# Per-batch convolution kernels from a context: token-major layer norm with transposes, rewritten with channels on the partitions

### What does this kernel compute?

```python
eh = _gelu(_ln(ctx @ hist_W + hist_b, hist_ln_g, hist_ln_b))      # 16 x 1601 x 256, exact gelu
aw = _gelu(eh @ ctx_W1 + ctx_b1) @ ctx_W2 + ctx_b2                # 16 x 1601 x 1, through 64 channels
aw = softmax(aw, axis=1)                                         # over the 1601 tokens
cc = sum(eh * aw, axis=1)                                        # 16 x 256
kp = _gelu(_ln(cc @ kg_W1 + kg_b1, kg_ln_g, kg_ln_b)) @ kg_W2 + kg_b2
kernels = softmax(kp.reshape(16, 16, 9), axis=-1)
```

### Which lines change?

The stage is written anew, with the 256 channels in two halves on partitions and the tokens along the row, in four chunks of 400 or 401 tokens per batch. The channel mean is subtracted from the weights and the bias once, so products come out centred. ScalarE adds the bias and writes them to SBUF; GpSimd squares them and adds the two halves. Four narrow products sum the squares of a batch over the partitions into one tile (32 rows per chunk), on which one root and one reciprocal are taken per batch; products with a selecting matrix spread each chunk's row over 128 partitions. VectorE multiplies by it from PSUM, and ScalarE applies scale, offset and gelu in one instruction for each half and pair of chunks. The 64-channel product takes two chunks side by side in column tiles; the last one writes its result to all partitions through a weight repeated over the columns. The weighted sum over tokens is a multiply-and-reduce on VectorE. No transposes of tiles and no maximum over partitions are left. Each engine runs 79 unrolled steps, with a chunk entering at each of the first 64. The clearing of the tap rows moves from VectorE's tail to GpSimd. Cut to its core (unchanged lines at the margins only, removed functions are those shown above):

```diff
     C4 = C // 4
-    NF = (KT + 1) // 2
-    NG = (KT + 3) // 4
+    CHUNKS = [(0, 400), (400, 400), (800, 400), (1200, 401)]
+    CW = 401
+    NCH, NPR = 4 * B, 2 * B
+    NEH = 5
...
+        sq = sc.sb("sq", [P, 2, CW])
+        total = [sc.sb(f"total{u}", [P, 4, CW]) for u in range(2)]
+        sel = sc.sb("sel", [P, P])
+        sd = sc.sb("sd", [P, CW])
+        rstd = [sc.sb(f"rstd{u}", [P, CW]) for u in range(2)]
+        eh = [sc.sb(f"eh{u}", [P, 2, S2]) for u in range(NEH)]
+        h1 = [sc.sb(f"h1{u}", [P, CW]) for u in range(2)]
+        aw = [sc.sb(f"aw{u}", [P, S2]) for u in range(2)]
+        junk = sc.sb("junk", [P, S2])
...
+        x_ps = sc.ps("x_ps", [P, 2, 512])
+        r_ps = sc.ps("r_ps", [P, 2, 512])
+        var_ps = sc.ps("var_ps", [P, 512])
+        mix_ps = sc.ps("mix_ps", [P, 512])
+        aw_ps = sc.ps("aw_ps", [P, 2, 512])
...
+        NSTEP = NCH + 15
+        def chunk(n):
+            return CHUNKS[n % 4]
+        def pair_at(i, lag):
+            return (i - lag) // 2 if (i - lag) % 2 == 0 and 0 <= (i - lag) // 2 < NPR else None
+        def batch_at(i, lag):
+            return (i - lag) // 4 if (i - lag) % 4 == 0 and 0 <= (i - lag) // 4 < B else None
 
...
+            for b in range(2, B):
+                sp.wait_ge(x_full, 2 * 4 * (b - 1))
+                sp.dma_start(ctxT[b % 2][:, :], A["ctxT"][b]).then_inc(c_loaded[b % 2], 16)
...
+            for n in range(NCH):
+                at, w = chunk(n)
+                b, k = n // 4, n % 4
+                x = eh[b % NEH][:, :, at:at + w]
+                pool.wait_ge(x_kept, 2 * n + 2)
+                if n >= 1:
+                    pool.wait_ge(added, n)
+                nc.gpsimd.tensor_tensor(sq[:, :, 0:w], x, x, ALU.mult).then_inc(squared, 1)
+                pool.wait_ge(squared, n + 1)
+                if b >= 2 and k == 0:
+                    pool.wait_ge(var_full, b - 1)
+                nc.gpsimd.tensor_tensor(total[b % 2][:, k, 0:w], sq[:, 0, 0:w], sq[:, 1, 0:w],
+                                        ALU.add).then_inc(added, 1)
+            nc.gpsimd.memset(rows0[:, :, :], 0.0).then_inc(cleared, 1)
         @block.tensor
...
+            def first_product(n):
+                at, w = chunk(n)
+                b = n // 4
+                if n == 0:
+                    pe.wait_ge(first_loaded, 16)
+                elif n == 1:
+                    pe.wait_ge(c_loaded[0], 16)
+                elif n % 4 == 0:
+                    pe.wait_ge(c_loaded[b % 2], 16 * (b // 2 + 1))
+                for c in range(2):
+                    if n >= 1:
+                        pe.wait_ge(x_kept, 2 * (n - 1) + c + 1)
+                    nc.tensor.matmul(x_ps[:, c, 0:w], hwc[:, c * P:(c + 1) * P],
+                                     ctxT[b % 2][:, at:at + w], start=True, stop=True).then_inc(x_full, 1)
+            def variance(b):
+                pe.wait_ge(added, 4 * b + 4)
+                if b >= 1:
+                    pe.wait_ge(rooted, b)
+                for k in range(4):
+                    last = nc.tensor.matmul(var_ps[32 * k:32 * k + 32, 0:CW], ones[:, 0:32], total[b % 2][:, k, :],
+                                            start=True, stop=True, tile_position=(0, 32 * k))
+                last.then_inc(var_full, 1)
+            def spread_root(m):
+                b, j = m // 2, m % 2
+                pe.wait_ge(inverse, b + 1)
+                if m >= 1:
+                    pe.wait_ge(z_done, 2 * m)
+                for side in range(2):
+                    k = 2 * j + side
+                    part = slice(32 * k, 32 * k + 32)
+                    last = nc.tensor.matmul(r_ps[:, side, 0:chunk(k)[1]], sel[part, :],
+                                            rstd[b % 2][part, 0:chunk(k)[1]], start=True, stop=True,
+                                            tile_position=(32 * k, 0))
+                last.then_inc(spread, 1)
+            def mix(m):
+                b, j = m // 2, m % 2
+                pe.wait_ge(eh_done, 2 * m + 2)
+                if m >= 1:
+                    pe.wait_ge(h1_done, m)
+                w = chunk(2 * j + 1)[1]
+                for c in range(2):
+                    for side in range(2):
+                        at = chunk(2 * j + side)[0]
+                        last = nc.tensor.matmul(mix_ps[64 * side:64 * side + 64, 0:w], w1[:, c, :],
+                                                eh[b % NEH][:, c, at:at + w], start=(c == 0), stop=(c == 1),
+                                                tile_position=(0, 64 * side))
                 last.then_inc(mixed, 1)
+            def weigh(m):
+                pe.wait_ge(h1_done, m + 1)
+                if m >= 1:
+                    pe.wait_ge(aw_kept, 2 * m)
+                for side in range(2):
+                    w = chunk(2 * m + side)[1]
+                    half = slice(64 * side, 64 * side + 64)
+                    last = nc.tensor.matmul(aw_ps[:, side, 0:w], w2rep[half, :], h1[m % 2][half, 0:w],
+                                            start=True, stop=True, tile_position=(64 * side, 0))
+                last.then_inc(weighed, 1)
...
+            for i in range(NSTEP):
+                if i < NCH:
+                    first_product(i)
+                if pair_at(i, 8) is not None:
+                    spread_root(pair_at(i, 8))
+                if pair_at(i, 10) is not None:
+                    mix(pair_at(i, 10))
+                if pair_at(i, 11) is not None:
+                    weigh(pair_at(i, 11))
+                if batch_at(i, 5) is not None:
+                    variance(batch_at(i, 5))
         @block.scalar
+            def keep(n):
+                at, w = chunk(n)
+                b = n // 4
+                for c in range(2):
+                    act.wait_ge(x_full, 2 * n + c + 1)
+                    if b >= NEH and n % 4 == 0:
+                        act.wait_ge(pooled, 2 * (b - NEH) + c + 1)
+                    nc.scalar.activation(eh[b % NEH][:, c, at:at + w], x_ps[:, c, 0:w], ACT.Identity,
+                                         bias=hbc[:, c:c + 1]).then_inc(x_kept, 1)
+            def take_root(b):
+                act.wait_ge(var_full, b + 1)
+                if b >= 1:
+                    act.wait_ge(inverse, b)
+                nc.scalar.activation(sd[:, :], var_ps[:, 0:CW], ACT.Sqrt, bias=eps[:, 0:1]).then_inc(rooted, 1)
+            def gelu(m):
+                b, j = m // 2, m % 2
+                at, w = chunk(2 * j)[0], chunk(2 * j)[1] + chunk(2 * j + 1)[1]
+                act.wait_ge(z_done, 2 * m + 2)
+                for c in range(2):
+                    z = eh[b % NEH][:, c, at:at + w]
+                    nc.scalar.activation(z, z, ACT.Gelu, bias=hbeta[:, c:c + 1],
+                                         scale=hg[:, c:c + 1]).then_inc(eh_done, 1)
+            def mixed_gelu(m):
+                w = chunk(2 * m + 1)[1]
+                act.wait_ge(mixed, m + 1)
+                if m >= 2:
+                    act.wait_ge(weighed, m - 1)
+                nc.scalar.activation(h1[m % 2][:, 0:w], mix_ps[:, 0:w], ACT.Gelu, bias=b1[:, 0:1]).then_inc(h1_done, 1)
+            def exp(b):
+                act.wait_ge(negated, b + 1)
+                nc.scalar.activation(aw[b % 2][:, :], aw[b % 2][:, :], ACT.Exp, bias=negm[:, b % 2:b % 2 + 1],
+                                     accum_out=esum[:, b:b + 1]).then_inc(exped, 1)
+            for i in range(NSTEP):
+                if i < NCH:
+                    keep(i)
+                if pair_at(i, 9) is not None:
+                    gelu(pair_at(i, 9))
+                if pair_at(i, 10) is not None:
+                    mixed_gelu(pair_at(i, 10))
+                if batch_at(i, 6) is not None:
+                    take_root(batch_at(i, 6))
+                if batch_at(i, 14) is not None:
+                    exp(batch_at(i, 14))
         @block.vector
+            def invert(b):
+                dve.wait_ge(rooted, b + 1)
+                if b >= 2:
+                    dve.wait_ge(spread, 2 * (b - 1))
+                nc.vector.reciprocal(rstd[b % 2][:, :], sd[:, :]).then_inc(inverse, 1)
+            def normalise(m):
+                b, j = m // 2, m % 2
+                dve.wait_ge(spread, m + 1)
+                for side in range(2):
+                    n = 2 * m + side
+                    at, w = chunk(n)
+                    dve.wait_ge(squared, n + 1)
+                    z = eh[b % NEH][:, :, at:at + w]
+                    nc.vector.tensor_tensor(z, z, r_ps[:, side, 0:w].unsqueeze(1).broadcast_to([P, 2, w]),
+                                            ALU.mult).then_inc(z_done, 1)
+            def keep_weights(m):
+                b, j = m // 2, m % 2
+                dve.wait_ge(weighed, m + 1)
+                if j == 0 and b >= 2:
+                    dve.wait_ge(pooled, 2 * (b - 1))
+                    dve.wait_ge(negated, b - 1)
+                for side in range(2):
+                    k = 2 * j + side
```

(152 more changed lines are left out.)

186 lines of the change are left out of this document (39 added, 147 removed).

### What does the profiler show before the change?

How to read it: one execution, slowest core, us unless ns; L and a number is a source line. 1 busy time by engine, 2 the same in 40 slices (tenths; PEclk the granted TensorE clock), 3 DMA queues, 4 the chain that set the end, 5 groups by cost and what they waited for, 6 DMA issues and landing times. The chain is left out here.

```text
span 6207.0 us, 130164 instructions
## 1 busy us (share of the span) xinstructions
PE 4881.9 (79%) x48777; PEld 2796.5 (45%) x48904; DVE 3694.7 (60%) x10243; ACT 3051.9 (49%) x5808; POOL 1352.7 (22%) x912
## 2 busy tenths in 40 slices
PE   3899999975777559999994588471599999999956
PEld 1333333323444348898893556350133343333324
DVE  5888888837655444444442233313677777777738
ACT  1688888872333323333331334221166666666654
POOL 1111111102333210000003500213444344344112
PEclk6899999986767679999995799685599999999976
DMA  3444444300000042222221422022544544544200
GB/s 101 96 86 86 86 85 87 76 2 32 21 21 16 5 121 68 63 68 64 67 53 53 117 80 85 29 81 71 129 115 98 125 118 99 125 112 93 63 5 14
DMA packets 350359, 452.88 MB, mean 73 GB/s; under 512 B 31112, under 2 KB 269872, under 8 KB 349824
## 3 DMA queue, kind: packets, MB, share of 16 engines
q1 hardware_dynamic: 323984, 355.24, 24.2%
q0 software_dynamic: 25856, 90.29, 5.4%
HBM read 308.79 MB, written 124.05 MB: 70 GB/s over the span
## 5 line engine op out<-in xcount | busy, mean ns | idle before, releaser
L678 ACT ACTIVATE L_at_E<-L_at_ring 128x512 f32<-128x512 f32 (+1 forms) x3328 | 1805.5, 594 | 709.6 <-PE L_at_ring L834 666.7
L743 DVE CUSTOM_DVE_ANT_0 L_at_junk<-L_at_mx,L_at_MB 128x401 bf16<-128x401 f32 x2048 | 1059.1, 574 | 362.3 <-PE L_at_mx L890 320.5
L748 DVE TENSOR_REDUCE L_at_mpart<-L_at_mx 128x2 f32<-128x802 f32 x1024 | 967.7, 989 | 167.6 <-PE L_at_mx L884 160.0
L867 PE MATMUL L_at_o<-L_at_E,L_at_V 128*9 128x256 f32 x13312 | 1051.7, 388 | 9.7 <-issue 2.4
L2875 PE MATMUL L_at_c_ps<-L_at_band,L_at_A 128*128 128x129 f32 x6144 | 746.4, 278 | 21.6 <-issue 20.3
L2875 PEld LDWEIGHTS L_at_c_ps<-L_at_band,L_at_A 128*128 128x128 f32 x6144 | 718.6, 194 | 44.8 <-issue 24.2
L834 PE MATMUL L_at_ring<-L_at_QE,L_at_K 50*64 50x256 bf16 (+2 forms) x9728 | 679.7, 275 | 68.8 <-issue 23.7
L834 PEld LDWEIGHTS L_at_ring<-L_at_QE,L_at_K 50*64 50x64 bf16 (+2 forms) x9728 | 337.2, 105 | 475.9 <-ACT L_at_E L678 245.6
L3028 DVE CUSTOM_DVE_ANT_0 L_at_E<-L_at_c_ps,L_at_neg 128x256 f32<-128x256 f32 x512 | 197.1, 422 | 492.0 <-PE L_at_c_ps L2875 492.0
L890 PE MATMUL L_at_mx<-L_at_K,L_at_QE 48*64 48x401 bf16 x4096 | 426.0, 361 | 72.9 <-DMA L_at_QE<-L_qs 43.3
L2980 ACT ACTIVATE L_at_ET<-L_at_t_ps 128x512 f32<-128x512 f32 x256 | 152.9, 597 | 593.9 <-PE L_at_t_ps L2888 593.9
(11 more groups left out here) (444 smaller groups left out, 7132.0 us busy)
## 6 DMA issues: line engine op xcount, KB each, us to landing
L_ks<-L_at_kpart SPq DMA_DIRECT2D x192, 400.2 KB, 4.6
L_at_K<-L_ks SPq DMA_DIRECT2D x128, 600.4 KB, 10.1
L_at_band<-L_taps SPq DMA_DIRECT2D x128, 390.0 KB, 3.4
L_at_ctx<-in_ctxT_dram SPq DMA_DIRECT2D x32, 800.5 KB, 4.9
L_at_mask_in<-in_mask_dram POOLq DMA_DIRECT2D x32, 800.5 KB, 9.5
L_at_mask_in<-in_maskT_dram POOLq DMA_DIRECT2D x32, 768.0 KB, 7.6
L_hk_ctxT<-in_ctxT_dram SPq DMA_DIRECT2D x16, 800.5 KB, 4.3
L2a_at_ctxT<-in_ctxT_dram SPq DMA_DIRECT2D x16, 800.5 KB, 6.1
```

What stands on the lines that cost most here:

```text
L678: nc.scalar.activation(E[slot % NE_BUF][0:rows, g, :, :], bank(slot, "s", g)[0:rows, :].rearrange("p (e q) -> p e q", e=2), ACT.Exp, scale ...
L743: nc.vector.tensor_tensor_reduce(out=junk[:, 2 * (k % 2) + g, :], in0=mx_ps[k % 2][:, g, 0:CH], in1=MB[1 - s.u][:, qt, at:at + CH], scale= ...
L748: nc.vector.tensor_reduce(mpart[:, p // HALF, :, col, j], mx_ps[k % 2][:, :, 0:CH], axis=AX.X, op=ALU.max).then_inc(top_done, 1)
L867: last = nc.tensor.matmul(o_ps[32 * k:32 * k + HD + 1, 0:S], V[u][0:rows, t, 4 * quad + k, :], E[slot % NE_BUF][0:rows, k % 2, k // 2, :], ...
```

### How long did it take before?

| | |
|---|---|
| median of 3 runs | 6189.59 us (6183.92 to 6220.34) |
| the profiled execution, own time | 6208.54 us |
| its span | 6207.0 us |
| busy in the whole span: PE, DVE, ACT, POOL | 79%, 60%, 49%, 22% |
| stage of the change: first context load issued, last product of the taps started | 1437.2 us, 2132.3 us |

### What did the forecast say?

The prediction took a chain through engines in program order, over busy engines, to bound the old stage. The new stage, 296 + 22 + 37 + 30 = 385 us, loses about 313 of 698: 6190 becomes 5877, plus 8 gives 5885, range 5820 to 5985.

### What happened to the run time?

Change in run time: -5.4%.

The changed kernel takes 5864.06 us (median of 4 runs, 5853.33 to 5868.78) against 6195.52 us (4 runs, 6183.92 to 6220.34): ratio 0.9458, 95% interval 0.9424 to 0.9491, 331 us less. The prediction said 5885 us, 5820 to 5985.

What follows compares the result with a forecast made beforehand.

Steps and rivals of the forecast that it cites:

- the columns of TensorE: New stage, TensorE: 11,200 columns a batch, 21 us one after the other, near 13 if products in different array tiles overlap.
- a chain over busy engines: Old stage: engines in program order bound its 39 us a batch, TensorE 73% and VectorE 59% busy, VectorE's centring stretched.
- The sum: New stage: batches 296 us, filling 22, drain 37, network and store 30, together 385; about 313 of 698 us lost.
- the 18.5: New stage: us per batch taken from a loop of 16 to 19 us, 296 us in all.
- the loop: New stage: mixing product, its gelu, root and exponential with loads, next gelu, mixing product again; 16 to 19 us a batch.
- Filling: Start of the new stage: filling and first loads take 22 us.
- drain, network and store: End of the new stage: 15 draining steps of about 2.5 us make 37, the small network and the store 30.
- The 8 us added for contention: Whole time: 8 us added for some contention between VectorE and GpSimd, from 5877 to 5885 us.
- Two engine terms that held: New work per batch: GpSimd 11.2 us; VectorE 10.8 us plus perhaps 1 to 3 for a reciprocal of 401 columns.
- The terms that were mis-sized: New stage per batch: loop 18.5 us; ScalarE 9.7 us plus three table loads, 13.5 to 14; four engine numbers near 13.
- The tiles of the array: New stage, TensorE: if products in different tiles overlap, its work is near 13 us a batch instead of 21.
- The case the prediction feared: VectorE and GpSimd stretch each other, tiles don't overlap at low clock: 40 us or more a batch, about 6255 us; slower by over 1%: 0.01.

### Why was the prediction right, and where its reading was not?

**The main cause.** The kernel before called, once per batch, an all-reduce (a maximum over 128 partitions) on GpSimd. The profile lists it with 0.38 us, but GpSimd stands still for about 6 us before it, with its input ready, and 6.7 us after it. The last group of the batch, its gelu, the next root and the next centring queue behind that. Taking this operation alone out of the kernel before cut the time from 6204 to 6023 us, and the stage from 695.1 to 522.4 us: 173 of the 322 us that the stage lost in the change. TensorE's granted clock in the stage rose with it from 0.72 to 0.83, and what the clock gave of the 173 us is not separated. Putting one such operation per batch into the changed kernel, on a column nobody reads, added 84 us (5864 to 5948), 87 us to the stage, and lengthened a batch in mid-stage from 20.5 to 25.6 us. The new layout keeps a token's weight on all partitions, so that the maximum runs along the row and the operation is not needed.

The trace has two MODIFY_POOL_CONFIG instructions ahead of each all-reduce and two more ahead of the ordinary operation behind it, and a standstill of 6 to 7 us on each side. The Trainium skill, "GPSIMD Engine Reference", section "Instruction dispatch", says that the first call of a freshly loaded GpSimd kernel pays some 6 us (5.95 measured, from MODIFY_POOL_CONFIG on) that no profiled instruction shows. An estimate from that figure, once for the all-reduce and once for the ordinary operations loaded back, is about 12 us a batch; the trace agrees, with about 13.

**The rest of the gain.** With the all-reduce gone from the kernel before, leaving out three quarters of the full groups' transposes and of the copies back gave 20 us of the stage, and leaving out VectorE's centring instead gave 29. Each was taken out beside the all-reduce, not both together; the better of the two left 494 us, against 373 in the changed kernel. What the remaining 120 us divide into was not tried; the columns of TensorE (by the forecast's count 11,200 a batch, partly side by side in the array) and the shorter chain are only argued.

**The step that failed.** The prediction read the old stage as a chain over busy engines, with the centring stretched by GpSimd's work beside it. That a chain set the pace was right, but its costliest link was missing. The stretch is real (478 ns to 2615), but with the all-reduce already gone, leaving out the 12.7 us of centring shortened a batch only from 29.6 to 28.1 us; in the kernel with the all-reduce it was not tried. The all-reduce did not appear in that reading. Its listed time is 6.1 us in all, and its cost stood in the column of idle time (groups by line: busy us, mean ns, then idle time and what ended it):

```profile
L2373 POOL PARTITION_ALL_REDUCE L_hk_amax<-L_hk_amax x16 | 6.1, 378 | 177.1 <-issue 152.9 <-DVE L_hk_amax L2599 24.2
L2365 POOL TENSOR_TENSOR L_hk_pre<-L_hk_pre,L_hk_rstd 128x1024 f32<-128x1024 f32 x64 | 108.2, 1691 | 242.5 <-DVE L_hk_pre L2584 138.4 <-issue 104.1
```

The label "issue" stands where the profile shows nothing to wait for. Of the 152.9 us about 79 are the operation's own (14 times 5.5 to 5.8 us from its MODIFY_POOL_CONFIG on); the rest is waiting for its input, which the program has GpSimd await in an instruction ahead of it. The 104.1 us ahead of the next group follow the operation directly. The forecast survived because it did not subtract causes from the old time. It priced the new stage by itself and took the stage's measured length for the old one.

**The sum held, partly by luck.** The new stage was forecast at 385 us and took 382.5, the store's landing included. Sixteen batches were forecast at 18.5 us each, 296 in all, and the copies out of PSUM that let them in span 297.0 us (1449.3 to 1746.3). But the 18.5 was taken from a range of 16 to 19 without a sum behind it, and a full batch takes 20.5 us. The total fits because the first three batches entered in 8, 9 and 17 us, before the loop was full, which the forecast did not count. Filling was forecast at 22 us and took 15.8 (1433.5 to 1449.3, the first copy out of PSUM). From the last such copy to the store's issue at 1807.0 it was 60.7 us, and the store's landing 9.0 more, against 67 for drain, network and store. The old stage, with its store's landing counted too, was 704.5 us (1437.2 to 2141.7) and not 698, so it lost 322 us for 313 forecast. The 8 us added for contention are not separated by any run.

**Two engine terms that held.** GpSimd's work was 11.9 us a batch for 11.2, VectorE's 12.5 without the reading of its sums (199.4 / 16) for 12 to 14.

**The terms that were mis-sized.** The loop was put at 18.5 us a batch and took 20.5. ScalarE was put at 13.5 to 14 us a batch and worked about 16 (255.6 / 16). It was priced by 1.05 ns a column from 1024-column operations; the copies out of PSUM have 400 columns and took 588 ns, 1.47 ns a column. The forecast also put all four engines near 13 us; TensorE worked about 17 us a batch (16.7 in one of 20.6 us), at a mean clock of 0.83.

**The loop.** That a loop in program order through ScalarE and the mixing product sets the new pace was tested by leaving out its table loads (root and exponential replaced by identities). The time fell from 5864 to 5800 us, the stage by 54.5 us, a batch from 20.5 to 16.6 us, as much as the 3.85 us removed. TensorE's waiting for ScalarE's copies fell from 46.3 to 11.4 us; its waiting for the reciprocal of 2.66 us rose from 11.5 to 27.9 and came in all 16 batches. But its own products also took 33 us less (246.9 instead of 279.5), as its clock rose from 0.83 to 0.96. So the loads are shown to lie on the pace; how much of it is the loop and how much TensorE's lower clock stays open.

**The tiles of the array** did overlap. Four products of 401 columns in four column tiles took this long, in a stretch of clock 1.00 (timeline: start us, us):

```profile
1612.33 0.88 PE L2384 MATMUL L_hk_var_ps<-L_hk_total,L_hk_ones 128*32 128x401 f32 x8
1613.14 1.61 PE L2376 MATMUL L_hk_x_ps<-L_hk_ctxT,L_hk_hwc 128*128 128x400 f32 x4
```

Four tiled products in 0.88 us, against two whole ones of 400 columns in 1.61 us. The case the prediction feared, no overlap at a low clock, did not come.

### What carries over to other kernels?

Read the idle column of an operation that is costly to start, not only its busy time: 0.38 us listed, some 13 us on the chain. A cross-partition reduction on GpSimd between ordinary GpSimd work deserves a layout in which it isn't needed, or a place where nothing queues behind it. To forecast a rewritten stage, price the new loop by itself and subtract it from the old stage's measured length; and price short operations by rows of their own width. Take the time of a batch from the middle of the stage: the mean between loads said 18.8 us where a full batch took 20.5.

### What did the runs show of the hardware?

The standstill ahead of the all-reduce can run beside a wait. In the last batch of the kernel before the wait for VectorE's maximum is in the operation itself and no longer in an instruction ahead of it. Its MODIFY_POOL_CONFIG ran at 2090.1, and the operation came 0.13 us after its input, not 6 us:

```profile
2105.34 0.17 DVE L2599 TENSOR_REDUCE L_hk_amax<-L_hk_aw 128x1 f32<-128x13 f32 x1
2105.64 0.38 POOL L2373 PARTITION_ALL_REDUCE L_hk_amax<-L_hk_amax  x1 [15.79 <-DVE L_hk_amax L2599]
```

In these traces the contention between VectorE and GpSimd went with where the operands lie. The changed kernel's normalising multiply has one input in PSUM, and its 64 instances took 981 to 992 ns, whatever GpSimd did. The weighted sum over tokens has both inputs in SBUF: it took 1.82 to 2.14 us, and GpSimd's add of 0.89 us took 2.42 us when it met one:

```profile
1613.68 1.83 DVE L2553 CUSTOM_DVE_ANT_0 L_hk_junk<-L_hk_eh,L_hk_aw 128x1601 f32<-128x1601 f32 x1
1613.84 2.42 POOL L2357 TENSOR_TENSOR L_hk_total<-L_hk_sq 128x400 f32<-128x400 f32 x1
```

The Trainium skill, "SBUF — State Buffer", section "SBUF: two separate sides", has a VectorE operation with two SBUF inputs and a GpSimd operation that reads SBUF take a shared port in turn, each for its whole instruction. The add ends at 1616.26, 0.8 us behind the VectorE operation that started first, and the trace agrees.

After a standstill of TensorE its clock was lower. Behind 3.8 us idle (ScalarE busy with root, exponential and loads) the granted clock was 0.62 and 0.65 in the next two stretches, 9.4 us in all. These are means of the two levels, so most of that time passed at the lower, 1.2 GHz; then it was 1.00, the upper of 2.4 (us, then busy us and count of PE, PEld, DVE, ACT and POOL, granted clock, DMA):

```profile
1602.80:1606.50 3.70, 3.70 (x8) 1.17 (x8) 0.06 (x1) 3.67 (x5) 2.42 (x2) 0.62 0.00 0
1606.50:1612.20 5.70, 5.70 (x18) 2.08 (x16) 1.89 (x2) 2.74 (x6) 2.41 (x2) 0.65 0.00 0
1612.20:1619.00 6.80, 6.80 (x32) 2.60 (x32) 6.37 (x10) 4.85 (x6) 6.47 (x4) 1.00 0.00 0
```

The same mixing product took 2.94 us in the first half of the batch and 1.56 in the second. With the table loads left out TensorE's stops for ScalarE's copies were 11.4 us in the stage instead of 46.3, and its mean clock 0.96 instead of 0.83. So here a load of a table on ScalarE also cost TensorE's clock, where the one waited for the other.
